# Masked key copies moved to ScalarE, small sums to GpSimd, and row maxima passed in two halves

**Profile.** The page is one execution under the profiler, slowest core; times in us unless marked ns, Lnnn a source line. Parts: engine busy times, 40 slices in busy tenths (PEclk is TensorE's granted clock), DMA queues, the critical chain, the costliest instruction groups (busy, mean ns, idle before and its releaser), DMA issues.

```text
span 3473.0 us, 154754 instructions
## 1 busy us (share of the span) xinstructions
PE 2976.6 (86%) x67324; PEld 1935.1 (56%) x67324; DVE 2564.4 (74%) x9111; ACT 1787.6 (51%) x2037; POOL 1329.5 (38%) x2046
## 2 busy tenths in 40 slices
PE   5789888988998988898899898888988989855799
PEld 2656555665665665666566566556565656633333
DVE  3877778778778777878877878877787887735444
ACT  4354555564464555556556456555545545625222
POOL 2434533642642543454264254345335336400000
PEclk8899999999999999999999999999999999976899
DMA  3001101101101110110110111011011011020000
GB/s 110 8 26 48 40 11 49 48 7 45 49 24 28 48 28 24 49 45 6 48 49 22 29 49 27 25 49 37 14 48 48 3 48 40 3 97 0 6 9 9
DMA packets 60692, 117.62 MB, mean 34 GB/s; under 512 B 9841, under 2 KB 37873, under 8 KB 60065
## 3 DMA queue, kind: packets, MB, share of 16 engines
q1 hardware_dynamic: 56608, 95.58, 9.6%
q10 hardware_dynamic: 3456, 12.58, 1.3%
HBM read 66.18 MB, written 29.36 MB: 28 GB/s over the span
## 4 chain that ended last, share of the span: by engine, by line
PE 50%; DVE 30%; ACT 10%; issue 8%; DMA 1%; SPq 0%; DVEq 0%; ACTq 0%
PE acc L658 17%; PE ring L623 11%; DVE red L1034 10%; DVE red L1098 8%; PE ring L575 5%; ACT score L855 3%; DVE score L1070 3%; PE red L569 3%; PE acc L745 2%; PE acc L603 2%; PE ring L734 2%; PE ring L735 2%; ACT L763 2%; PE ring L586 1%; PE ring L515 1%
## 5 line engine op out<-in xcount | busy, mean ns | idle before, releaser
L623 PE MATMUL ring<-big 32*32 32x64 f32 (+5 forms) x26688 | 912.8, 291 | 178.1 <-issue 99.8
L658 PEld LDWEIGHTS acc<-score,big 32*32 32x32 f32 x37440 | 777.9, 135 | 314.1 <-issue 262.2
L658 PE MATMUL acc<-score,big 32*32 32x128 f32 (+6 forms) x37440 | 906.5, 248 | 48.2 <-issue 47.5
L1278 POOL TENSOR_TENSOR q_t<-q_t,score 128x64 f32<-128x64 f32 (+4 forms) x1728 | 860.1, 498 | 135.4
L623 PEld LDWEIGHTS ring<-big 32*32 32x32 f32 x26688 | 635.7, 136 | 465.1 <-issue 413.8
L1034 DVE TENSOR_TENSOR red<-red,score 128x32 f32<-128x32 f32 (+5 forms) x2520 | 759.8, 301 | 169.4 <-ACT score L855 98.4
L855 ACT ACTIVATE score<-ring 128x1024 f32<-128x1024 f32 (+3 forms) x456 | 419.8, 938 | 641.9 <-PE ring L623 641.7
L1070 DVE TENSOR_TENSOR score<-ring,score 128x64 f32<-128x64 f32 (+6 forms) x3312 | 662.8, 278 | 0.8
L875 ACT ACTIVATE score<-score 128x1024 f32<-128x1024 f32 (+3 forms) x456 | 430.2, 968 | 270.3 <-DVE score L1070 260.2
L1263 POOL TENSOR_TENSOR n_t<-big,n_t 128x1024 f32<-128x1024 f32 x24 | 56.8, 2365 | 1128.4 <-ACT n_t L870 1128.4
L1253 POOL TENSOR_TENSOR big<-big 128x512 f32<-128x512 f32 x240 | 301.9, 1258 | 449.3 <-DMA v_scratch<-big 432.3
(11 more groups left out here) (188 smaller groups left out, 2791.5 us busy)
## 6 DMA issues: line engine op xcount, KB each, us to landing
wb_s<-in_wb SPq DMA_DIRECT2D x24, 581.0 KB, 4.7
h_in<-h_scratch SPq DMA_DIRECT2D x24, 512.0 KB, 3.5
big<-big SPq DMA_DIRECT2D x384, 32.0 KB
v_scratch<-big SPq DMA_DIRECT2D x24, 512.0 KB, 2.8
big<-v_scratch SPq DMA_DIRECT2D x384, 32.0 KB
res<-h_scratch SPq DMA_DIRECT2D x24, 512.0 KB, 3.5
h_scratch<-att ACTq DMA_DIRECT2D x24, 512.0 KB, 3.3
wa_s<-in_wa SPq DMA_DIRECT2D x24, 193.5 KB, 2.5
```

The costliest lines, as they stand in the source:

```text
L623: last = mm(view_block(dst[p, c:c + n], rs), kd[p, :, j], view_queries(qry[p, :], rs), start=True, stop=True)
L658: last = mm(view_queries(acc[p, :], rs), vd[p, :, j], view_block(score[p, col + off:col + off + n], rs), start=(j == 0), stop=(j == LAST_H ...
L1278: P.tensor_tensor(r, r, s, ALU.add).then_inc(s_den, 1)
```

**Timings so far.**

| what | value |
|---|---|
| timed median | 3474.58 us |
| profiled execution | 3474.78 us, span 3473.0 us |
| busy: PE, DVE, ACT, POOL | 86%, 74%, 51%, 38% |
| mean granted TensorE clock | 0.937 |
| chain that ended last | PE 50%, DVE 30%, ACT 10%, issue 8% |
| ACT L855, copy from `ring`, up to 1024 columns | 938 ns mean |
| the keys' 16 DMA issues (SPq L466), one iteration | 10.85 us from 1538.47 us |
| ACT L844, queries to SBUF, one iteration | 1541.57 us, 1.11 us, after 3.27 us idle |
| ACT L836, values to SBUF, same iteration | 1548.64 us, 1.99 us, after 5.96 us idle |

**Computes.**

```
smask[i, j] = ((i & j) == 0)                       # 1024 x 1024
scores = einsum('bhqd,bhkd->bhqk', q, k) / sqrt(8)
a      = softmax(scores * smask, axis=-1)          # a masked score counts as 0, not as -inf
att    = einsum('bhqk,bhkd->bhqd', a, v)
h = ln(h + att @ wo + bo);  ff = gelu(h @ w1 + b1) @ w2 + b2;  h = ln(h + ff)
```

**Patch.** The 16 DMAs that copied the keys into `kd` are gone, and so is the clearing of `kd`; ScalarE writes `kd` whole in four copies of 128x1024, each scaled by a 0/1 column of `sel`. High blocks' pieces of at most 32 columns go from VectorE's list of sums to GpSimd's. Masks, transposes, reductions and the shift work on the upper and the lower 512 queries separately, and the first feed-forward product pair uses `acc` and `ring[:, 1]` rather than `acc` twice.

```diff
-        LOWP = [p for p in MAXP if p[1] < GAP[1]]
-        HIGHP = [p for p in MAXP if p[1] >= GAP[1]]
+        SMALL = 32
+        LOWP = [p for p in MAXP if p[1] < GAP[1] or p[3] <= SMALL]
+        HIGHP = [p for p in MAXP if p[1] >= GAP[1] and p[3] > SMALL]
...
-        UP_BANKS = (acc, red)
+        UP_BANKS = ((acc, ring[:, 1, :]), (red, red))
...
-                sp.wait_ge(s_kev, it + 1)
-                sp.sem_inc(s_past, 1)
-                sp.wait_ge(s_full, ONE + it * SUNITS)
-                for h in range(HEADS):
-                    p = slice(h * HD, (h + 1) * HD)
-                    sp.dma_start(kd[p, h % 4 * LO:(h % 4 + 1) * LO, :],
-                                 keys[p].rearrange("p (l j) -> p l j", l=LO)).then_inc(s_kx, 16)
...
-                    if t or p:
+                    if t:
                         pe.wait_ge(s_gelu, i * 2 * FCH + FCH * t + 2 * p)
...
-                pe.wait_ge(s_free, ONE + it * SUNITS + SUNITS)
-                if with_tail:
-                    tail(it - 1, "up00")
-
-                pe.wait_ge(s_max, it * MAX_STEPS + MAX_STEPS)
-                for cols in TILE_COLS:
+                pe.wait_ge(s_max, it * MAX_STEPS + UPPER_MASKED)
+                pe.wait_ge(s_free, ONE + it * SUNITS + SUNITS - 1)
+                for cols in TILE_COLS[4:]:
                     last = nc.tensor.transpose(ring[:, 0, cols], q_t[:, cols], ident[:])
                 last.then_inc(s_rtr, 1)
                 if with_tail:
+                    tail(it - 1, "up00")
+                pe.wait_ge(s_free, ONE + it * SUNITS + SUNITS)
+                if with_tail:
                     tail(it - 1, "up01")
-                pe.wait_ge(s_m, it * M_STEPS + M_STEPS)
-                for cols in TILE_COLS:
-                    last = nc.tensor.transpose(red[:, cols], q_t[:, cols], ident[:])
-                last.then_inc(s_mb, 1)
+
+                pe.wait_ge(s_max, it * MAX_STEPS + MAX_STEPS)
+                for cols in TILE_COLS[:4]:
+                    last = nc.tensor.transpose(ring[:, 0, cols], q_t[:, cols], ident[:])
+                last.then_inc(s_rtr, 1)
+                for k, half_cols in enumerate((TILE_COLS[4:], TILE_COLS[:4])):
+                    pe.wait_ge(s_m, it * M_STEPS + 2 * k + 2)
+                    for cols in half_cols:
+                        last = nc.tensor.transpose(red[:, cols], q_t[:, cols], ident[:])
+                    last.then_inc(s_mb, 1)
                 if with_tail:
                     tail(it - 1, "down0")
...
+                    act.wait_ge(s_kev, n + 1)
+                    for m in range(4):
+                        last = A(kd[:, m * LO:(m + 1) * LO, :].rearrange("p l j -> p (l j)"), keys, ACT.Copy,
+                                 scale=sel[:, HEADS + m:HEADS + m + 1])
+                    last.then_inc(s_kx, 1)
...
+                tops = (slice(HALF, SEQ), slice(BLOCKS // 2, BLOCKS)), (slice(0, HALF), slice(0, BLOCKS // 2))
+                for k, (cols, groups) in enumerate(tops):
+                    dve.wait_ge(s_rtr, it * 2 + k + 1)
+                    V.tensor_reduce(m_tok[:, groups], ring[:, 0, cols].rearrange("p (g l) -> p g l", l=LO), AX_X, ALU.max)\
+                        .then_inc(s_m, 1)
+                    dve.wait_ge(s_m, it * M_STEPS + 2 * k + 1)
+                    V.tensor_tensor(lanes[:, groups], spread_lanes(m_tok)[:, groups], spread_lanes(floor)[:, groups],
+                                    ALU.max).then_inc(s_m, 1)
+                for k, (cols, groups) in enumerate(tops):
+                    dve.wait_ge(s_mb, it * 2 + k + 1)
+                    V.scalar_tensor_tensor(out=ring[:, 0, cols].rearrange("p (i l) -> p i l", l=LO),
+                                           in0=red[:, cols].rearrange("p (i l) -> p i l", l=LO), scalar=-1.0,
+                                           in1=neg_b[:, 0:BLOCKS // 2], op0=ALU.mult, op1=ALU.add).then_inc(s_b, 1)
```

More of the change, by code:

```diff
@@ L212, in adaln_kernel @@
         cnt = sb("cnt", [128, SEQ // 128])
-        sel = sb("sel", [128, HEADS])
+        sel = sb("sel", [128, HEADS + 4])
         floor = sb("floor", [128, BLOCKS])
@@ L296, in adaln_kernel @@
         s_vst = sem("v_stored")
-        s_kx = sem("diag_keys_loaded")
+        s_kx = sem("diag_keys_written")
         s_vx = sem("diag_values_loaded")
@@ L352, in adaln_kernel @@
         PRE_LN, ITER_LN = 2 * BATCH, 4
-        M_STEPS, REC_STEPS = 2, 3
+        M_STEPS, REC_STEPS = 4, 3
         TILE_COLS = [slice(c * 128, (c + 1) * 128) for c in range(SEQ // 128)]
@@ L388, in adaln_kernel @@
         MAX_STEPS = NMAX + 4
-        LOWP = [p for p in MAXP if p[1] < GAP[1]]
-        HIGHP = [p for p in MAXP if p[1] >= GAP[1]]
+        UPPER = sum(p[1] >= GAP[1] for p in MAXP)
+        SMALL = 32
+        LOWP = [p for p in MAXP if p[1] < GAP[1] or p[3] <= SMALL]
+        HIGHP = [p for p in MAXP if p[1] >= GAP[1] and p[3] > SMALL]
         LOW_READ, HIGH_READ = ([sum(q <= u for q, *_ in part) if any(q == u for q, *_ in part) else 0
                                 for u in range(SUNITS)] for part in (LOWP, HIGHP))
+        MASK_AFTER = 13
+        UPPER_MASKED = sum(u <= MASK_AFTER for u, *_ in MAXP) + 2
         DEN_AFTER, SPREAD_AFTER = 0, 2
@@ L401, in adaln_kernel @@
         ACT_SLOT = {6: ["square0"], 8: ["log0", "rstd0"], 9: ["affine0"]}
-        MASK_AFTER = 13
         PE_EXP_SLOT = {1: ["up10"], 3: ["up11"], 5: ["down1"], 7: ["mean2"], 9: ["var2"]}
@@ L479, in _ @@
             load_input(0)
-            sp.wait_ge(s_zero, 2)
+            sp.wait_ge(s_zero, 1)
             load_attention(0)
@@ L568, in tail @@
                     for c in range(2):
-                        mm(UP_BANKS[t][:, c * HALF:(c + 1) * HALF], w1[:, 2 * p + c, :], att[:, t * HALF:(t + 1) * HALF],
+                        mm(UP_BANKS[t][p][:, c * HALF:(c + 1) * HALF], w1[:, 2 * p + c, :], att[:, t * HALF:(t + 1) * HALF],
                            start=True, stop=True).then_inc(s_w1, 1)
@@ L602, in den_by_token @@
                 for c, cols in enumerate(TILE_COLS):
-                    last = mm(acc[:, c * HEADS:(c + 1) * HEADS], q_t[:, cols], sel[:], start=True, stop=True)
+                    last = mm(acc[:, c * HEADS:(c + 1) * HEADS], q_t[:, cols], sel[:, 0:HEADS], start=True, stop=True)
                 last.then_inc(s_dtok, 1)
@@ L609, in iteration @@
                 pe.wait_ge(s_qev, it + 1)
-                pe.wait_ge(s_kx, it * 256 + 256)
+                pe.wait_ge(s_kx, it + 1)
                 for u in range(SUNITS):
@@ L821, in tail @@
                         act.wait_ge(s_w1, i * 2 * FCH + FCH * t + k + 1)
-                        A(gl[:, k, :], UP_BANKS[t][:, c * HALF:(c + 1) * HALF], ACT.Gelu, bias=b1[k]).then_inc(s_gelu, 1)
+                        A(gl[:, k, :], UP_BANKS[t][p][:, c * HALF:(c + 1) * HALF], ACT.Gelu, bias=b1[k]).then_inc(s_gelu, 1)
                 else:
@@ L866, in iteration @@
                 A(e_tok[:], q_t[:].rearrange("p (g l) -> p g l", l=LO)[:, :, 0], ACT.Exp, scale=-1.0).then_inc(s_etok, 1)
-                act.wait_ge(s_b, it + 1)
+                act.wait_ge(s_b, it * 2 + 2)
                 if with_tail:
@@ L880, in iteration @@
                     if with_next and u == KEV_AFTER:
-                        act.wait_ge(s_kx, it * 256 + 256)
                         evacuate(it + 1, "k")
@@ L1024, in iteration @@
                     s = view_block(score[:, col + off:col + off + n], rs)
-                    high = k - (NMAX - len(HIGHP))
+                    high = k - (NMAX - UPPER)
                     side = "q_t" if high > 0 and high % 2 else "red"
@@ L1057, in iteration @@
                 assert steps + 2 == MAX_STEPS
[L1058 to L1067, removed]
+                tops = (slice(HALF, SEQ), slice(BLOCKS // 2, BLOCKS)), (slice(0, HALF), slice(0, BLOCKS // 2))
[11 more added lines that the diff above has]
+                                           in1=neg_b[:, 0:BLOCKS // 2], op0=ALU.mult, op1=ALU.add).then_inc(s_b, 1)
+                dve.wait_ge(s_b, it * 2 + 2)
                 for k, (u, col, off, n, rs) in enumerate(MAXP):
@@ L1239, in _ @@
             P = nc.gpsimd
-            for rows in (kd, vd):
-                P.memset(rows, 0.0).then_inc(s_zero, 1)
+            P.memset(vd, 0.0).then_inc(s_zero, 1)
             pool.wait_ge(s_eps, 2)
@@ L1265, in _ @@
                 base = it * len(LOWP)
-                pool.wait_ge(s_mb, it + 1)
+                pool.wait_ge(s_mb, it * 2 + 2)
                 pool.wait_ge(s_etok, it * 2 + 1)
@@ L1304, in _constants @@
         "ident": np.eye(128, dtype=np.float32),
-        "sel": (p[:, None] // LO == np.arange(HEADS)[None, :]).astype(np.float32),
+        "sel": np.concatenate([p[:, None] // LO == np.arange(HEADS)[None, :],
+                               p[:, None] // HD % 4 == np.arange(4)[None, :]], axis=1).astype(np.float32),
         "mean": np.full((128, 128), 1.0 / D, np.float32),
```

**Predicted.** VectorE's sums set the pace at an iteration's end, then TensorE would bind. About 3.6 us saved an iteration, over some 23 iterations 83 us, gives 3392 us, range 3366 to 3424.

**Effect.** Change in run time: -5.8%.

The changed kernel takes 3269.86 us, median of 4 runs (3263.99 to 3271.56); the kernel before took 3469.93 us beside it. The ratio is 0.942, 95% interval 0.9396 to 0.9445: 200 us faster, where the forecast was some 83 us and a range of 3366 to 3424 us.

What follows compares the result with a forecast made beforehand.

Steps and rivals of the forecast that it cites:

- the price of the first score unit: Iteration's end: unit 0's 3.31 us still precede the denominators' product, so 2.3 to 2.5 us saved, not VectorE's 6.
- which engine would bind at the end: Iteration's end: VectorE ends near 1547, GpSimd near 1545, so TensorE binds, its last product with the values at 1549.11.
- the forecast's slower case: GpSimd's moved sums take 0.75 us apiece, denominators come 2.3 us later, about 3495 us; chance of slower 0.03.
- the copies on ScalarE hide: Four ScalarE copies, about 1 us each, fill idle time and delay the queries about 1 us, costing nothing.
- the turn: From scores to shift: upper transposes leave the path; first product with the values comes 1.2 to 1.4 us earlier.

**Why the prediction was wrong: the direction and the waits were right, the price of the first score unit was not.**

**Main cause of the measured outcome.** The change keeps TensorE from standing between two iterations. "The border" is the place where one iteration passes into the next, around VectorE's addition L1106, which follows the last product with the values and comes ahead of the product L603 that gathers the denominators. Before, TensorE stood there for VectorE's sums and for the keys' DMAs, and its granted clock was half for 8.50 us an iteration around it; after, for 1.07 us. So the border became shorter twice: the wait from the last product with the values to the addition fell from 5.11 to 0.48 us, and the score stage that follows, from the addition's start to the last mask, fell from 55.75 to 54.23 us. Together they are 6.15 of the 8.14 us won an iteration. The change touches within the score stage only the order of TensorE's work at its end; with that put back alone the stage still took 54.19 us. That its gain comes from the clock is shown by the kernel before with 16 useless products (128x128, results overwritten) in TensorE's idle time: 3440.68 us, 37 us faster, with time at half the clock down to 0.78 us and the score stage at 53.97 us.

**Right in the main: which engine would bind at the end.** It was forecast that VectorE's sums and GpSimd's would both end before the last product with the values. They end 0.8 us and 3.8 us before it on average. But VectorE has one operation of 0.69 us more ahead of the addition, which joins the two results: at 16 of the 22 borders it still ends last, so that the addition starts up to 1.2 us behind the last product, and most of the 0.48 us left come from that. Of the 24 moved sums 17 have 32 columns and take 251 ns on GpSimd, as its rows of before had it, and the others less; the 0.75 us of the forecast's slower case did not come. VectorE's sums got 5.5 us shorter for the forecast 6. With all sums back on VectorE the kernel took 3440.47 us, 171 us more than the changed one: 4.99 us an iteration for the wait and 2.42 us in the score stage, of which 1.82 came back when the standing TensorE was given useless products (3399.49 us). The Trainium skill, GPSIMD Engine Reference, section 3.1, puts a two-input add of 2048 fp32 values on GpSimd at 1.96 times VectorE's time. At 32 columns the traces show a smaller factor: 251 ns against 199, or 1.26, so small sums are cheaper to move than that figure says (VectorE's sums before, then GpSimd's after; the number behind the busy time is the mean):

```profile
L1098 DVE TENSOR_TENSOR red<-red,score 128x32 f32<-128x32 f32 x408 | 81.2, 199 | 14.1
...
L1289 POOL TENSOR_TENSOR q_t<-q_t,score 128x32 f32<-128x32 f32 x792 | 198.7, 251 | 62.0
```

**Right: the copies on ScalarE hide.** The four copies of the keys, which replace the DMAs, take 4.26 us, and the queries behind them are still ready 2.96 us before the projection that waits for them starts (1455.31 against 1458.27 us). With the DMAs back in place of the copies the kernel took 3394.48 us, 125 us more.

**Right in kind, low in size: the turn.** Forecast 1.2 to 1.4 us an iteration for passing the row maxima in two halves, measured 1.79 (8.58 to 6.79 us from the last mask to the first product with the values). The transposes and the feed-forward product came 1.46 us earlier at the borders compared; before, the product with the values had also waited some 0.3 us for the exponential. With the turn alone undone the kernel took 3316.74 us, 47 us more.

**The step that failed: unit 0's 3.31 us were taken as its price, and the score stage was put at no gain.** The prediction let unit 0, the first unit of scores, start at the end of the last product with the values and then had its 3.31 us "still stand ahead of the denominators' product", so that of 4.5 us won at the addition only 2.3 to 2.5 were kept. But those 16 products cost 3.31 us because they ran mostly at half the clock: TensorE had stood for 1.95 us, and the granted clock over 1551.0 to 1554.4 us was 0.57. At the full clock they take 1.93 us, and the denominators' product starts 1.46 us behind the addition's start, as it did before. So all 4.63 us were kept, about 2.2 us an iteration more than forecast: 1.38 of them are the price of unit 0, 0.54 come from the one border that was read, whose wait was 4.57 us where the mean is 5.11, and some 0.3 are not assigned. On top came the 1.52 us of the score stage, which the sum had at nothing without a reason, and 0.5 us of the turn and 0.2 us of the values' stage: 4.4 us over 23 iterations are 101 us. Ahead of the first and behind the last addition, 13.4 us more were gained that the sum did not have and that no run explains. Together they are about 115 of the 117 us by which the gain was missed.

**What made the step look safe.** The prediction read one border and counted it 23 times. That border was among the mildest: half the clock lasted 3.4 us there and 8.5 us on average, and the iteration that ends at it took 122.9 us for an average of 125.35. At another border unit 0 took 3.64 us, the denominators' product 3.60, and the 120 products behind it 6.12 for 4.12 in the kernel after. The page's line of the granted clock shows 9 tenths at all 22 of these borders, being an average over 87 us a slice. The Trainium skill, TensorE: Matmul & The Clock Gate, section on HAM oscillation, tells of a kernel that waits for a DMA ahead of each tile and so starts each at 1.2 GHz. The trace agrees: the granted clock was 0.76 over the 28 us around one border before and 1.00 around one after.

**Rival that fell.** That unit 0 was slow because of the DMA beside it, 160 GB/s at the border read. In the kernel before itself it took 1.94 us at another border with 270 GB/s and a granted clock of 1.00, and 3.30 us at one with 29 GB/s and a clock of 0.57.

**The parts together.** Undone one at a time the moved sums cost 171 us, the copies of the keys 125 and the turn 47, 343 in all, for a gain of 200. The sums and the keys' DMAs both ended at the same border, so that putting either back brings much of its standing back, and the slow clock with it (8.87 and 5.03 us an iteration at half).

**What to carry to other kernels.**

Before you take a TensorE duration from a trace as a price, look at the granted clock over just that stretch and at the idle time ahead of it: a wait that you remove may also shorten what follows it (here 3.64 us to 1.93 for the same 16 products). Where two waits end at one point, remove both, or much of the gain of either stays hidden; and read more than one iteration, for the clock differs between them. A short stretch of useless products where TensorE must stand can be worth it (1.1% here), if it fits: a little too many of them cost more (0.5% slower).

**What the runs showed that was not expected.**

- 32 useless products of 128x128, each with its own weight load, took 0.24 us each, against 0.14 us for a 128x128 transpose in the same kernel (1.09 us for 8).
- Some 35 us behind the addition TensorE's granted clock falls to half once more, for 2.8 us an iteration on average both before and after the change. No run took this away, and its cause stays open.
